# A pair sum that waits for a maximum, and written-out last steps, in a two-layer attention kernel

## The chip, the cores and the metric

The kernel runs on one core of a Trainium2 chip. Five engines work on their own instruction lists and meet through semaphores: TensorE (PE in the rows; its weight loads are PEld), VectorE (DVE), ScalarE (ACT), GpSimd (POOL) and SyncE (SP), which here only issues DMAs. The metric is the time of one execution on the device in microseconds.

## The reference, cut to what matters

32 sequences of 128 tokens with 128 features go through four stages, all in float32, each added to its input:

```python
x = x + _L0_xattn_ref(_layernorm(x), ctx_1024, ctx_1024, W_q, W_k, W_v, W_o)     # A: 16 heads of 8, rope
x = x + _L0_ffn_ref(_layernorm(x), norm_w, wq, keys, expert_down, expert_up)     # B: 1024 experts
x = x + _L1_xattn_ref(_layernorm(x), ctx_1024, Wq, bq, Wk, bk, Wv, bv, Wo, bo)   # C: 16 heads, keys by stride
x = x + _L1_ffn_ref(_layernorm(x), rhs)                                          # D: product in int8 steps
```

In B each of eight heads compares a token with two sets of 32 keys, takes the 16 largest sums of one key of either set, and weighs those experts by the positive part of the sum:

```python
s1, i1 = jax.lax.top_k(sim[0], K)
s2, i2 = jax.lax.top_k(sim[1], K)
all_scores = (s1[..., :, None] + s2[..., None, :]).reshape(B, T, HEADS, K * K)
final_scores, pk = jax.lax.top_k(all_scores, K)
hidden = jax.nn.gelu(jnp.einsum('btd,bthkd->bthk', x_norm, wd)) * jax.nn.relu(final_scores)
```

## The kernel before

A tile is one sequence: 128 tokens on the partitions. The weights are loaded and transposed once at the start (`turn`, `key_weights`, `turn_rhs`). After that the tiles run through the stages in a software pipeline written by hand: in step s every engine has a fixed list of pieces, each for the tile that is due there, for example the exponentials of A of tile s - 1 beside the expert weights of B of tile s - 3 and the stages C and D of still earlier tiles. The first steps are written out, and a loop over s does the others, up to the last tile's end, where `at` leaves out the tiles that don't exist. The order on an engine is the order of the calls; semaphores, each counted up by its producer, hold a piece until what it needs is there. On TensorE a `by` argument names the semaphore that frees the PSUM bank a piece writes.

The pieces that matter here:

- `largest(t, g)` (VectorE, L1165): maxima of A's scores of tile t, read from PSUM. The first call takes two groups of heads and counts `a_max` up by two, the second takes the third group, the third the fourth. ScalarE's `exps` (L762) wait for them, and TensorE's `weights` (L404) transpose what those wrote.
- `pair_sums(t, h)` (GpSimd, L980): for head h all 32 x 32 sums of one key of either set, from `b_sim` in SBUF to one of four buffers `b_sum`. Head 5 is the exception: `pair_sums_here` (VectorE, L1252) makes its sums, to `b_here`. So GpSimd makes seven per tile; the one for head 0 is called the first pair sum.
- `expert_weights(t, h)` (VectorE, L1269): compares the sums of head h with the token's threshold and keeps the sum or zero, `b_w`. It reads the sums twice and writes SBUF. It is called weight h in the prediction; weight 5 reads `b_here`.
- `pairs_of_largest`, `pairs_of_first`, `pairs_of_second` (GpSimd, L995, L1002, L1008): candidate sums for the threshold; the last waits for `b_rest` of VectorE. `roots` (GpSimd, L964) makes the reciprocal roots `rstd` for the normalisations.
- `experts` (TensorE, L466) adds the heads' weights up in PSUM (`H`); `weighted` (VectorE, L1276) multiplies them with the hidden activations to `b_cg`; `feed_forward` (L478) makes stage B's output of it.
- `warm(n, by)` (TensorE, L350): products of ones with ones into a part of `H` that nobody reads; here, dummy products.

In a step the first pair sum of tile s - 2 stands on GpSimd behind the pairs of the largest, and in front of the pairs of the first:

```python
at(s - 3, pair_sums, 7)
at(s - 2, pairs_of_largest)
at(s - 2, pair_sums, 0)
at(s - 2, pairs_of_first)
```

On VectorE the third group's maxima of tile s - 1 stand directly ahead of weight 5 of tile s - 3 and the fourth group's behind it.

Of the kernel before, what the change touches and what calls it, by code (L numbers as in the profile page):

```python
# [8 lines left out]
ACT = mybir.ActivationFunctionType  # L9
# [67 lines left out]
def build(nc, x, ctxt, wq0, wk0, wv0, wo0, norm_w, subq, keys, down, up,  # L77
# [36 lines left out]
    with ExitStack() as stack:  # L114
# [184 lines left out]
        def _(pe):  # L299
# [285 lines left out]
            warm(4, by=())  # L585
            warm(4, by=())
            warm(4, by=())
# [8 lines left out]
            scores(0, by=((), (), ("a_rope_ready", 1)))  # L596
# [3 lines left out]
            weights(0, 0, by=())  # L600
            weights(0, 1, by=("a_vready", 1))
            turn(4)
            weigh(0, 0, by=("a_ptcopy", 1))
            weights(0, 2, by=("a_exp", 3))
            weigh(0, 1)
            key_weights()
            weights(0, 3, by=("a_exp", 4))
            weigh(0, 2)
            warm(4, by=("tr_copied", 4))
            weigh(0, 3)  # L610
            turn(5)
            heads_back_a(0, by=("a_ptcopy", 3))
            turn(6)
            output_rows_a(0, by=("a_ptcopy", 2))
            warm(4, by=("tr_copied", 6))
            warm(4, by=("tr_copied", 6))
            output_a(0, by=("a_ht_ready", 1))
            warm(4, by=("tr_copied", 6))
            warm(4, by=("tr_copied", 6))
            turn(7)  # L620
            turn_rhs()
            rows_a(1, by=("a_ptcopy", 4))
            keys_c(0, by=("x1_ready", 1))
# [24 lines left out]
            output_a(1, by=("a_ht_ready", 2))
            warm(4, by=("bias_ready", 1))
            hidden(0, 1)  # L650
            rows_b(1, by=("a_o_ready", 2))
            similarities(1, by=("b_xst_ready", 2))
            rows_a(2, by=("a_ptcopy", 8))
            experts(0, 0, (0,))
            warm(4, by=("b_gelu", 2))
            project_a(2, by=("xct_ready", 3))
            warm(4, by=("b_gelu", 2))
            warm(4, by=("b_gelu", 2))
            values_a(2, by=("a_ot_ready", 2))
            warm(4, by=("b_gelu", 2))  # L660
            experts(0, 0, (1,))
            scores(2, by=(("a_exp", 6), ("b_here_ready", 2), ("a_rope_ready", 3)))
            keys_c(1, by=("x1_ready", 2))
            experts(0, 1)
            experts(0, 2)

            for s in range(5, STEPS):
# [42 lines left out]
                at(s - 4, experts, 2)  # L710

        @block.scalar
        def _(act):
# [181 lines left out]
            normalise_a(1)  # L895
            take_rows_a(1)
            take_rows_b(0)
            spread_keys_c(0)
            take_similarities(0)
            spread_keys_a(1)  # L900
            take_values_a(1)

            for s in range(5, STEPS):
# [33 lines left out]
                at(s - 4, spread_keys_c)  # L937

        @block.gpsimd
        def _(pool):  # L940
# [72 lines left out]
            roots(0)  # L1013
            rotated_a(1)
            pairs_of_largest(0)
            pairs_of_first(0)
            pair_sums(0, 0)
            pairs_of_second(0)
            pair_sums(0, 1)
            pair_sums(0, 2)  # L1020
            pair_sums(0, 3)
            roots(1)
            pair_sums(0, 4)
            rotated_a(2)
            pair_sums(0, 6)
            pairs_of_largest(1)
            pair_sums(0, 7)
            pair_sums(1, 0)
            pairs_of_first(1)
            pairs_of_second(1)  # L1030
            pair_sums(1, 1)
# [3 lines left out]
            roots(2)  # L1035
            rotated_a(3)
            pair_sums(1, 6)
# [5 lines left out]
            for s in range(5, STEPS):  # L1043
# [12 lines left out]
                at(s - 2, pairs_of_first)  # L1056

        @block.vector
        def _(dve):
# [304 lines left out]
            rotate_a(0)  # L1364
            turned(0)
            turned(1)
            largest(0, 0)
            turned(2)
            largest(0, 2)
            turned(3)  # L1370
            largest(0, 3)
            turned(4)
            scaled_keys()
            stats_a(1)
            turned(5)
            sums_a(0)
            heads_a(0)
            columns()
            turned(6)
            add_x1(0)  # L1380
            stats_b(0)
            mean_a(1)
            mean_b(0)
            variances(0)
            shifts(0)
            turned(7)
            quantised_rhs()
# [36 lines left out]
            largest(2, 3)
            expert_weights(0, 5)
            first_again(1)
            pairs_first(1)
            pairs_rest(1)
            expert_weights(0, 6)
            expert_weights(0, 7)  # L1430
            mean_a(3)
# [7 lines left out]
            add_x2(0)  # L1439
            add_x1(2)  # L1440
            stats_c(0)
            stats_b(2)
            mean_c(0)
            mean_b(2)
# [9 lines left out]
            mean_a(4)  # L1454
            largest(3, 0)
            first_again(2)
            top_rest(2)
            largest(3, 2)
            expert_weights(1, 5)
            largest(3, 3)  # L1460
# [3 lines left out]
            for s in range(5, STEPS):  # L1464
# [47 lines left out]


# [40 lines left out]
```

How the kernel before makes its waits and increments, by code:

```python
def wait(eng, sem, value):  # L72
    if value > 0:
        eng.wait_ge(sem, value)
# [11 lines left out]
    def early(eng, signal, value, t):  # L86
        if t < EARLY and value > 0:
            eng.wait_ge(S[signal], value)
# [11 lines left out]
    def freed(eng, by, *users):  # L101
        if by is not None:
            if by:
                eng.wait_ge(S[by[0]], by[1])
            return
        for signal, per, nth, t in users:
            if 0 <= t < TILES:
                eng.wait_ge(S[signal], per * t + nth)
                return
# [138 lines left out]
        @block.sync  # L251
# [26 lines left out]
            def store(t):  # L278
                sp.wait_ge(S["d_out_ready"], t + 1)
                sp.dma_start(out[t, :, :], d_out[:, t % NOUT, :]).then_inc(stored[t % NOUT], 16)
# [5 lines left out]
            at(1, load_x)  # L286
            at(1, load_ctx)
            for to, of in rest:
                sp.dma_start(to, of).then_inc(S["rest_loaded"], 16)
            for s in range(STEPS):
                at(s + 2, load_x)
                at(s - 8 + 1, store)
                at(s + 2, load_ctx)
            for i in range(NOUT):
                sp.wait_ge(stored[i], 16 * len(range(i, TILES, NOUT)))
# [1 line left out]
        @block.tensor  # L298
        def _(pe):
            pe.wait_ge(S["ones_ready"], 1)
            def first_turns():
                pe.wait_ge(S["setup_pool"], 4)
                pe.wait_ge(S["first_loaded"], FIRST_LOADED)
                for j in range(4):
                    last = pe.transpose(M0[:, j * P:(j + 1) * P], raw[:, WQ0 + j, :], ident)
                last.then_inc(S["first_tr"], 1)
```

## Time and profile before

| What | Value |
|---|---|
| Median of 3 runs | 1020.53 us (1016.77 to 1021.02) |
| The profiled execution's own time | 1022.34 us |
| Its span, first to last instruction | 1020.4 us |
| TensorE busy | 903.7 us (89%) |
| VectorE busy | 940.4 us (92%) |
| ScalarE busy | 730.8 us (72%) |
| GpSimd busy | 704.5 us (69%) |
| Mean granted TensorE clock | 0.953 |

Busy time counts an instruction from its start to its end, also where it stands still in between because another engine holds something that it needs. TensorE's products are pipelined, so its busy time says less than that of the others. The granted clock is a share of 2.4 GHz.

### The profile page before, as it was taken

The page shows a single profiled execution, that of the slowest core. Times are in us where ns is not written, and L with a number is a line of the kernel's source. Part 1 is how long each engine was busy: PE and PEld are TensorE (multiplying, and loading weights), DVE is VectorE, ACT ScalarE, POOL GpSimd, SP SyncE. Part 2 cuts the span into 40 slices and gives each one's busy share as a digit, 9 for nine tenths or more (in the row PEclk, how much of TensorE's full clock was granted, in tenths as well). Part 3 has the DMA queues.
Part 4 walks back from the last instruction along what each step waited for, and adds up shares of the span by engine and source line. Part 5 has one row for each costly group of instructions (what it writes and reads, how often), then busy time and mean ns, then how long its engine had stood idle before and what let it go on. Part 6 is the DMA issues. An engine that isn't in the chain of part 4 may idle for free.

```text
span 1020.4 us, 24245 instructions
## 1 busy us (share of the span) xinstructions
PE 903.7 (89%) x7424; PEld 730.5 (72%) x7424; DVE 940.4 (92%) x3459; ACT 730.8 (72%) x2274; POOL 704.5 (69%) x471
## 2 busy tenths in 40 slices
PE   7776889999999999998999999999999999999885
PEld 6555677777777777877777777777777787777774
DVE  3668998999999999999999999999999999989882
ACT  3444777878687778877787787877877777777453
POOL 1345777687677777877778778777787777767830
PEclk9889998999899999999999999999999999989895
DMA  5000000000000000000000000000000000000000
GB/s 150 6 6 4 4 6 7 10 9 9 9 2 9 10 9 9 9 10 9 3 8 9 10 9 10 9 9 5 6 10 9 10 9 7 4 2 4 4 4 11
DMA packets 20543, 11.20 MB, mean 11 GB/s; under 512 B 3904, under 2 KB 20160, under 8 KB 20288
## 3 DMA queue, kind: packets, MB, share of 16 engines
q1 hardware_dynamic: 19168, 8.08, 2.9%
q10 hardware_dynamic: 1248, 1.57, 0.5%
q8 instruction: 62, 1.02, 0.4%
q14 instruction: 65, 0.53, 0.2%
HBM read 7.54 MB, written 2.10 MB: 9 GB/s over the span
## 4 chain that ended last, share of the span: by engine, by line
DVE 43%; issue 30%; POOL 14%; PE 7%; ACT 5%; DVEq 0%; DMA 0%; ACTq 0%; POOLq 0%
DVE b_w L1269 14%; POOL b_sum L980 11%; DVE b_crest L1227 5%; DVE b_ctop L1233 4%; ACT a_kbd L753 3%; PE H L466 3%; DVE b_rest L1206 3%; DVE c_nmax L1299 3%; DVE a_nmax L1165 3%; DVE b_cg L1276 2%; POOL a_qkt L970 2%; DVE b_ctop L1220 2%; ACT a_p L762 1%; PE PT L415 1%; PE M L404 1%
## 5 line engine op out<-in xcount | busy, mean ns | idle before, releaser
L980 POOL TENSOR_TENSOR b_sum<-b_sim 128x1024 f32<-128x1024 f32 x224 | 493.2, 2218 | 101.4 <-DVE b_w L1269 101.4
L1269 DVE SCALAR_TENSOR_TENSOR b_w<-b_sum,b_thr 128x1024 f32<-128x1024 f32 x224 | 296.7, 1329 | 0.5 <-issue 0.3
L466 PE MATMUL H<-const,b_w 128*128 128x128 f32 x2048 | 280.6, 285 | 6.4 <-DVE b_w L1269 6.3
L466 PEld LDWEIGHTS H<-const,b_w 128*128 128x128 f32 x2048 | 237.1, 147 | 28.4 <-DVE b_w L1269 12.2
L849 ACT ACTIVATE c_p<-SC,c_nmax 128x128 f32<-128x128 f32 (+3 forms) x512 | 110.1, 332 | 42.8 <-DVE c_nmax L1299 42.7
L1008 POOL TENSOR_TENSOR b_cand<-b_rest,b_top 128x256 f32<-128x256 f32 x32 | 49.4, 1545 | 99.7 <-DVE b_rest L1206 99.7
L762 ACT ACTIVATE a_p<-M,a_nmax 128x128 f32<-128x128 f32 x256 | 75.2, 407 | 51.7 <-DVE a_nmax L1165 51.7
L1269 DVE SCALAR_TENSOR_TENSOR b_w<-b_here,b_thr 128x1024 f32<-128x1024 f32 x32 | 90.0, 2814 | 0.0
L964 POOL TENSOR_TENSOR rstd<-variance,neghalf 128x4 f32<-128x4 f32 (+3 forms) x37 | 34.4, 930 | 76.6 <-DVE variance L1141 74.5
L731 ACT ACT_TABLE_LOAD x64 | 82.1, 1283 | 1.1
L404 PE MATMUL M<-const,a_p 128*128 128x128 f32 x256 | 44.6, 301 | 42.1 <-ACT a_p L762 42.0
L762 ACT ACTIVATE a_p<-SC,a_nmax 128x128 f32<-128x128 f32 x256 | 69.4, 382 | 2.9 <-DVE a_nmax L1165 2.9
L404 PEld LDWEIGHTS M<-const,a_p 128*128 128x128 f32 x256 | 29.4, 150 | 55.6 <-ACT a_p L762 50.0
L457 PE MATMUL H<-b_xst,down_t 128*128 128x128 f32 x512 | 67.9, 276 | 0.0
L478 PE MATMUL M<-up_sb,b_cg 128*128 128x128 f32 x512 | 64.7, 281 | 0.0
L457 PEld LDWEIGHTS H<-b_xst,down_t 128*128 128x128 f32 x512 | 62.1, 191 | 0.0
L478 PEld LDWEIGHTS M<-up_sb,b_cg 128*128 128x128 f32 x512 | 61.7, 197 | 0.4 <-DVE b_cg L1276 0.2
L995 POOL TENSOR_TENSOR b_cand<-b_top 128x64 f32<-128x64 f32 (+1 forms) x96 | 58.8, 637 | 3.9 <-DVE b_top L1200 3.9
L1227 DVE MATCH_REPLACE8 b_crest<-b_ctop,b_cand 128x94 f32<-128x94 f32 x256 | 58.0, 236 | 0.0
L415 PE MATMUL PT<-a_pt,a_v 128*32 128x128 f32 x1024 | 57.3, 299 | 0.1
L1276 DVE TENSOR_TENSOR b_cg<-H,b_g 128x512 f32<-128x512 f32 x64 | 43.3, 677 | 12.5 <-PE H L466 12.5
L388 PE MATMUL SC<-a_kbd,a_qkt 32*128 32x512 f32 x128 | 36.1, 639 | 20.1 <-ACT a_kbd L753 17.9
(169 smaller groups left out, 2118.6 us busy)
## 6 DMA issues: line engine op xcount, KB each, us to landing
a_x<-in_x_dram SPq DMA_DIRECT2D x32, 64.0 KB, 2.1
out_dram<-d_out SPq DMA_DIRECT2D x32, 64.0 KB, 1.7
a_ctx<-in_ctx_dram SPq DMA_DIRECT2D x64, 8.0 KB, 1.6
raw<-in_L_ffn_wq_dram ACTq DMA_DIRECT2D x1, 1024.0 KB, 5.9
a_ctx<-in_ctx_dram SPq DMA_DIRECT2D x32, 32.0 KB, 1.9
a_ctx<-in_ctx_dram SPq DMA_DIRECT2D x32, 16.0 KB, 1.7
raw<-n_L_ffn_expert_down_dram SPq DMA_DIRECT2D x1, 512.0 KB, 4.9
up_sb<-in_L_ffn_expert_up_dram SPq DMA_DIRECT2D x1, 512.0 KB, 5.0
```

What stands on the lines that cost most here:

```text
L404: last = pe.transpose(weights_a_at[g][:, j * P:(j + 1) * P], a_p[:, g, j * P:(j + 1) * P], ident)
L415: last = pe.matmul(heads_a_at[32 * j:32 * j + 32, g * P:(g + 1) * P], a_v[:, t % 2, h, :], a_pt[:, g, j * P:(j + 1) * P], start=True, stop ...
L457: last = pe.matmul(H[:, c * P:(c + 1) * P], down_t[:, c, :], b_xst[:, t % 2, :], start=True, stop=True)
L466: last = pe.matmul(H[:, c * P:(c + 1) * P], b_w[:, h % NW, c * P:(c + 1) * P], ident, start=(h == 0 and c % 4 == 0), stop=(h == EH - 1), i ...
L478: last = pe.matmul(ffn_at, b_cg[:, t % 2, c * P:(c + 1) * P], up_sb[:, c, :], start=(c == 0), stop=(c == EC - 1))
L731: act.activation(unused[:, to:to + 1], neghalf[:, 0:1], function)
L762: last = act.activation(a_p[:, g, j * P:(j + 1) * P], scores_a_at[g][:, j * P:(j + 1) * P], ACT.Exp, bias=a_nmax[:, t % 2, h:h + 1])
L849: last = act.activation(c_p[:, g, OFF1[c]:OFF1[c] + NK1[c]], SC[:, sc:sc + NK1[c]], ACT.Exp, bias=c_nmax[:, t % 2, c, g:g + 1])
L980: pool.tensor_tensor(b_sum[:, (len(THERE) * t + k) % NS, :].rearrange("p (i j) -> p i j", j=NKEY), b_sim[:, t % 2, 2 * h, :].unsqueeze(2). ...
L1227: last = dve.match_replace(b_crest[:, h, :], b_ctop[:, h, 0:8], b_cand[:, h, 0:NCAND], LOW)
L1269: dve.scalar_tensor_tensor(b_w[:, h % NW, :], of, b_thr[:, t % 2, h:h + 1], of, ALU.is_ge, ALU.mult)\
L1276: dve.tensor_tensor(b_cg[:, t % 2, lo:hi], H[:, lo:hi], b_g[:, t % 2, lo:hi], ALU.mult)\
```

## The change

There are three parts.

First, `pair_sums` for head 0 waits for one more thing: the third group's maxima of the next tile (or, where there is none, all maxima). It holds from tile 5 on.

```diff
                 if k == 0:
                     pool.wait_ge(S["b_sim_ready"], t + 1)
 
+                    wait(pool, S["a_max"], min(GROUPS * (t + 1) + 3, GROUPS * TILES) if t > 4 else 0)
+
                 q = k - NS if k >= NS else k - NS + len(THERE)
```

Second, the first steps stand in another order on TensorE, ScalarE, GpSimd and VectorE. On TensorE:

```diff
-            warm(4, by=())
-            warm(4, by=())
-            warm(4, by=())
             first_turns()
             warm(4, by=())
             warm(4, by=())
             rows_a(0, by=("first_ready", 1))
             project_a(0, by=("xct_ready", 1))
+            warm(4, by=())
+            warm(4, by=())
             turn(0)
+            warm(4, by=())
+            scores(0, by=((), (), ("a_rope_ready", 1)))
+            warm(4, by=())
             values_a(0, by=())
+            warm(4, by=())
             turn(1)
...
+            output_rows_a(0, by=("a_ptcopy", 2))
+            warm(4, by=("tr_copied", 4))
+            warm(4, by=("tr_copied", 4))
+            output_a(0, by=("a_ht_ready", 1))
             key_weights()
...
+            rows_b(0, by=("a_o_ready", 1))
+            rows_a(1, by=("a_ptcopy", 4))
             turn(5)
...
+            similarities(0, by=("b_xst_ready", 1))
             turn(6)
```

and on ScalarE, where `exps` of tile 0 now stand together:

```diff
+            take_values_a(0)
             exps(0, 0)
-            take_values_a(0)
             exps(0, 1)
+            exps(0, 2)
+            exps(0, 3)
             take_weights(0, 0)
-            exps(0, 2)
             take_weights(0, 1)
             take_weights(0, 2)
-            exps(0, 3)
             take_weights(0, 3)
```

Third, the loop ends with step 31 on all four engines, and the steps from 32 on are written out piece by piece, in an order of their own, on TensorE with dummy products among them:

```diff
-            for s in range(5, STEPS):
+            for s in range(5, 32):
...
+            output_c(30, by=("c_o_ready", 31))
+            warm(4, by=("b_cg_ready", 64))
+            product_d(29, by=("c_ot_ready", 31))
+            warm(4, by=("b_cg_ready", 64))
+            weights_c(31, 0, by=("x3_ready", 31))
+            warm(4, by=("b_cg_ready", 64))
+            weights_c(31, 1, by=("d_yqt_ready", 30))
...
+            warm(4, by=("b_cg_ready", 64))
+            output_c(31, by=("c_o_ready", 32))
+            warm(4, by=("b_cg_ready", 64))
+            warm(4, by=("b_cg_ready", 64))
+            warm(4, by=("b_cg_ready", 64))
+            warm(4, by=("b_cg_ready", 64))
+            rows_d(30, by=("c_ptcopy", 64))
+            product_d(30, by=("c_ot_ready", 32))
```

On VectorE the written-out end has, among others:

```diff
+            expert_weights(31, 1)
+            expert_weights(31, 2)
+            expert_weights(31, 3)
+            largest_c(30)
+            expert_weights(31, 4)
```

The order of the instructions shows three places. On GpSimd, in a step of the loop, with the semaphores that an instruction waits for, before:

```order
L970 TENSOR_TENSOR a_qkt<-a_rope 128x256 [waits a_score,a_rope_ready]
L980 TENSOR_TENSOR b_sum<-b_sim 128x1024 [waits b_w_ready]
L995 TENSOR_TENSOR b_cand<-b_top 128x8x14 [waits b_c2,b_t1]
L995 TENSOR_TENSOR b_cand<-b_top 128x8x8 x2
L980 TENSOR_TENSOR b_sum<-b_sim 128x1024 [waits b_w_ready,b_sim_ready]
L1002 TENSOR_TENSOR b_cand<-b_sim,b_top 128x8x32
L1008 TENSOR_TENSOR b_cand<-b_rest,b_top 128x8x32 [waits b_t2]
```

and in the changed kernel (the lines' numbers are higher by some 380):

```order
L1350 TENSOR_TENSOR a_qkt<-a_rope 128x256 [waits a_score,a_rope_ready]
L1362 TENSOR_TENSOR b_sum<-b_sim 128x1024 [waits b_w_ready]
L1377 TENSOR_TENSOR b_cand<-b_top 128x8x14 [waits b_c2,b_t1]
L1377 TENSOR_TENSOR b_cand<-b_top 128x8x8 x2
L1362 TENSOR_TENSOR b_sum<-b_sim 128x1024 [waits b_w_ready,a_max,b_sim_ready]
L1384 TENSOR_TENSOR b_cand<-b_sim,b_top 128x8x32
L1390 TENSOR_TENSOR b_cand<-b_rest,b_top 128x8x32 [waits b_t2]
```

The order is the same, and the first pair sum has one more semaphore to wait for, `a_max`.

On TensorE, in the first tile's attention: L404 transposes its weights, L415 weighs the values, L321 turns stage B's weights, L329 is `key_weights`, L423 to L434 are the attention's output, L350 are the dummies. Before:

```order
L415 MATMUL PT<-a_pt,a_v 32x128 x4
L404 MATMUL M<-const,a_p 128x128 x4
L415 MATMUL PT<-a_pt,a_v 32x128 x4
L329 MATMUL H<-wt 128x32 x16
L404 MATMUL M<-const,a_p 128x128 x4
L415 MATMUL PT<-a_pt,a_v 32x128 x4
L350 MATMUL H<-ones 128x128 x2
L415 MATMUL PT<-a_pt,a_v 32x128 x4
L321 MATMUL H<-const,raw 128x128 x4
L423 MATMUL M<-const,a_ht 128x128 x4
L321 MATMUL H<-const,raw 128x128 x4
L429 MATMUL B<-const,a_o 128x128
```

and in the changed kernel:

```order
L404 MATMUL B<-const,a_p 128x128 x4
L404 MATMUL M<-const,a_p 128x128 x8
L415 MATMUL PT<-a_pt,a_v 32x128 x16
L321 MATMUL H<-const,raw 128x128 x4
L350 MATMUL H<-ones 128x128 x2
L423 MATMUL M<-const,a_ht 128x128 x4
L350 MATMUL H<-ones 128x128 x4
L429 MATMUL B<-const,a_o 128x128
L350 MATMUL H<-ones 128x128 x4
L434 MATMUL PT<-wt,a_ot 128x128
L329 MATMUL H<-wt 128x32 x16
L440 MATMUL M<-const,b_xs 128x128
```

The 16 products of `key_weights` have moved from the middle of the attention to behind its output, and `rows_b` (L440) follows them at once.

On TensorE at the very end: the last tile's stage C (L552 and L554 weigh the values, L563 to L569 are the output) and stage D (L576, L583). Before:

```order
L552 MATMUL B<-c_va,c_pt 128x9
L554 MATMUL B<-c_vb,c_pt 128x27
L563 MATMUL PT<-const,c_o 128x128
L576 MATMUL M<-const,d_yr 128x128
L568 MATMUL B<-wt,c_ot 128x128
L569 MATMUL B<-attn_bias,ones 128x128
L583 MATMUL PT<-rhs_q,d_yqt 128x128
L576 MATMUL M<-const,d_yr 128x128
L583 MATMUL PT<-rhs_q,d_yqt 128x128
```

and in the changed kernel:

```order
L552 MATMUL B<-c_va,c_pt 128x9
L554 MATMUL B<-c_vb,c_pt 128x27
L350 MATMUL H<-ones 128x128 x2
L563 MATMUL PT<-const,c_o 128x128
L350 MATMUL H<-ones 128x128 x2
L568 MATMUL B<-wt,c_ot 128x128
L569 MATMUL B<-attn_bias,ones 128x128
L350 MATMUL H<-ones 128x128 x8
L576 MATMUL M<-const,d_yr 128x128
L583 MATMUL PT<-rhs_q,d_yqt 128x128
L576 MATMUL M<-const,d_yr 128x128
L583 MATMUL PT<-rhs_q,d_yqt 128x128
```

Twelve dummies now stand among the last tile's products, eight of them in a row ahead of stage D, and tile 30's stage D (the first L576 and L583 of the four) stands behind the last output instead of around it.

## Rows read from the trace of the kernel before

**Rows 1.** Stretches: span, busy time by engine, granted clock, DMA.
```profile
0.00:124.30 124.30, 93.37 (x716) 73.80 (x717) 87.65 (x314) 62.16 (x182) 54.56 (x60) 0.92 0.12 35
124.30:914.80 790.50, 724.94 (x6129) 585.91 (x6128) 773.75 (x2885) 612.99 (x1916) 595.49 (x378) 0.98 0.03 8
914.80:996.70 81.90, 71.78 (x534) 60.83 (x534) 72.83 (x236) 48.06 (x152) 53.36 (x31) 0.92 0.02 4
996.70:1020.40 23.70, 13.62 (x49) 9.92 (x49) 6.19 (x25) 7.60 (x28) 1.10 (x2) 0.50 0.03 9
```

**Rows 2.** VectorE's waits, 210 to 914 us: total, times, longest.
```profile
DVE b_cg L1276 <- PE H L466: 9.5, 6, 2.3
```

**Rows 3.** Instructions on b_here: duration min/median/max in ns.
```profile
L1269 DVE SCALAR_TENSOR_TENSOR b_w<-b_here,b_thr x32: 1260/3006/3015, 78.5 to 983.4; 128x1024 f32<-128x1024 f32 x32
```

**Rows 4.** Timeline of VectorE in one step: start, duration, instruction.
```profile
541.94 1.28 DVE L1269 SCALAR_TENSOR_TENSOR b_w<-b_sum,b_thr 128x1024 f32<-128x1024 f32 x1
...
544.61 1.46 DVE L1269 SCALAR_TENSOR_TENSOR b_w<-b_sum,b_thr 128x1024 f32<-128x1024 f32 x1
...
546.19 0.67 DVE L1165 TENSOR_REDUCE a_nmax<-M 128x4 f32<-128x512 f32 x1
546.78 3.01 DVE L1269 SCALAR_TENSOR_TENSOR b_w<-b_here,b_thr 128x1024 f32<-128x1024 f32 x1
...
551.18 1.26 DVE L1269 SCALAR_TENSOR_TENSOR b_w<-b_sum,b_thr 128x1024 f32<-128x1024 f32 x1
...
563.88 1.27 DVE L1269 SCALAR_TENSOR_TENSOR b_w<-b_sum,b_thr 128x1024 f32<-128x1024 f32 x1
```

**Rows 5.** Timeline of GpSimd in that step, with its idle time before.
```profile
541.96 3.02 POOL L980 TENSOR_TENSOR b_sum<-b_sim 128x1024 f32<-128x1024 f32 x1 [1.31 <-DVE b_w L1269]
544.94 1.90 POOL L995 TENSOR_TENSOR b_cand<-b_top 128x112 f32<-128x112 f32 x3
546.81 1.91 POOL L980 TENSOR_TENSOR b_sum<-b_sim 128x1024 f32<-128x1024 f32 x1
548.67 1.61 POOL L1002 TENSOR_TENSOR b_cand<-b_sim,b_top 128x256 f32<-128x256 f32 x1
553.82 1.61 POOL L1008 TENSOR_TENSOR b_cand<-b_rest,b_top 128x256 f32<-128x256 f32 x1 [3.53 <-DVE b_rest L1206]
555.38 5.66 POOL L980 TENSOR_TENSOR b_sum<-b_sim 128x1024 f32<-128x1024 f32 x3
561.13 1.01 POOL L964 TENSOR_TENSOR rstd<-variance,neghalf 128x4 f32<-128x4 f32 x1
563.97 4.82 POOL L980 TENSOR_TENSOR b_sum<-b_sim 128x1024 f32<-128x1024 f32 x2 [1.83 <-DVE b_w L1269]
```

**Rows 6.** Timelines of TensorE and ScalarE in that step.
```profile
551.78 0.63 PE L404 MATMUL M<-const,a_p 128*128 128x128 f32 x4 [1.43 <-ACT a_p L762]
...
550.50 1.14 ACT L762 ACTIVATE a_p<-M,a_nmax 128x128 f32<-128x128 f32 x4 [1.78 <-DVE a_nmax L1165]
```

**Rows 7.** Stretches around the same place one step later (columns as rows 1).
```profile
575.62:580.25 4.63, 3.51 (x37) 2.03 (x35) 4.63 (x13) 2.85 (x10) 3.49 (x3) 1.00 0.00 0
580.30:583.70 3.40, 3.09 (x19) 2.41 (x20) 3.40 (x19) 1.54 (x4) 1.06 (x1) 0.50 0.02 7
```

**Rows 8.** Start: timelines of TensorE and ScalarE; projections from the chain that ended last.
```profile
22.74 3.76 PE L329 MATMUL H<-wt 128*128 128x32 f32 x32
...
37.12 1.61 PE M L367 x8
...
40.47 0.60 ACT L724 ACTIVATE b_sim<-M 128x512 f32<-128x512 f32 x1 [1.88 <-PE M L447]
```

**Rows 9.** End: timelines of VectorE and TensorE.
```profile
975.49 4.92 DVE L1269 SCALAR_TENSOR_TENSOR b_w<-b_sum,b_thr 128x1024 f32<-128x1024 f32 x2
...
969.87 0.60 PE L540 MATMUL M<-const,c_p 128*128 128x128 f32 x4
...
1005.18 1.12 PE L540 MATMUL M<-const,c_p 128*128 128x128 f32 x4
```

More of the change, by code:

```diff
@@ new lines, in _ @@
+            weigh_c(26, 0, by=("c_ptcopy", 53))
+            rows_b(29, by=("x2_ready", 28))
+            similarities(29, by=("b_xst_ready", 30))
+            rows_a(30, by=("c_ptcopy", 54))
+            weigh_c(26, 1)
+            project_a(30, by=("xct_ready", 31))
+            rows_c(27, by=("d_out_ready", 25))
+            hidden(28, 1)
+            output_rows_c(26, by=("c_xt_ready", 28))
+            rows_d(25, by=("a_rope_ready", 31))
+            queries_c(27, by=("b_here_ready", 30))
@@ L1041, in _ @@
             pair_sums(2, 0)
-            for s in range(5, STEPS):
+            for s in range(5, 32):
                 at(s - 3, pairs_of_second)
@@ L1462, in _ @@
             expert_weights(1, 6)
-            for s in range(5, STEPS):
+            for s in range(5, 32):
                 at(s - 4, expert_weights, 7)
@@ new lines, in _ @@
+            threshold(29)
+            expert_weights(29, 0)
+            inverse_d(26)
+            expert_weights(29, 1)
+            result(25)
+            pair_sums_here(30, 5)
+            sums_c(27)
+            heads_c(27)
+            factor_d(26)
+            rotate_a(31)
+            top_first(30)
+            expert_weights(29, 2)
+            expert_weights(29, 3)
+            largest(31, 0)
+            add_x3(27)
+            expert_weights(29, 4)
+            first_again(30)
+            expert_weights(29, 5)
@@ new lines, in _ @@
+            largest(31, 2)
+            expert_weights(29, 6)
+            largest(31, 3)
+            stats_d(27)
+            mean_d(27)
+            top_rest(30)
+            expert_weights(29, 7)
+            pairs_first(30)
+            largest_c(28)
+            weighted(29, 0)
+            sums_a(31)
+            heads_a(31)
+            weighted(29, 1)
+            pairs_rest(30)
+            amax_d(27)
+            add_x2(29)
+            add_x1(31)
+            stats_c(29)
+            stats_b(31)
@@ new lines, in _ @@
+            mean_c(29)
+            mean_b(31)
+            variances(31)
+            pairs_second(30)
+            shifts(31)
+            threshold(30)
+            expert_weights(30, 0)
+            scale_d(27)
+            expert_weights(30, 1)
+            inverse_d(27)
+            result(26)
+            expert_weights(30, 2)
+            factor_d(27)
+            pair_sums_here(31, 5)
+            sums_c(28)
+            heads_c(28)
+            expert_weights(30, 3)
+            top_first(31)
@@ new lines, in _ @@
+            threshold(31)
+            variances(32)
+            expert_weights(31, 0)
+            shifts(32)
+            amax_d(28)
+            scale_d(28)
+            result(27)
+            sums_c(29)
+            heads_c(29)
+            inverse_d(28)
+            factor_d(28)
+            expert_weights(31, 1)
[3 more added lines that the diff above has]
+            expert_weights(31, 4)
+            expert_weights(31, 5)
+            expert_weights(31, 6)
@@ new lines, in _ @@
+            expert_weights(31, 7)
+            add_x3(29)
+            stats_d(29)
+            weighted(31, 0)
+            mean_d(29)
+            weighted(31, 1)
+            add_x2(31)
+            stats_c(31)
+            mean_c(31)
+            variances(33)
+            shifts(33)
+            amax_d(29)
+            result(28)
+            scale_d(29)
+            sums_c(30)
+            inverse_d(29)
+            heads_c(30)
+            factor_d(29)
+            largest_c(31)
+            add_x3(30)
@@ new lines, in _ @@
+            result(29)
+            stats_d(30)
+            sums_c(31)
+            mean_d(30)
+            heads_c(31)
+            variances(34)
+            amax_d(30)
+            scale_d(30)
+            add_x3(31)
+            inverse_d(30)
+            stats_d(31)
+            factor_d(30)
+            mean_d(31)
+            variances(35)
+            amax_d(31)
+            scale_d(31)
+            inverse_d(31)
+            factor_d(31)
+            result(30)
+            result(31)
```

584 lines of the change are left out of this document (498 added, 86 removed).

## The prediction, on record before the changed kernel ran

> **What bounds the kernel now.** I read the table of stretches first. From 124.30 to 914.80 us, which is the loop over tiles, VectorE is busy for 773.75 of 790.50 us (98%), TensorE for 724.94, GpSimd for 595.49 [rows 1]. So the loop costs what VectorE's own list costs, and only what shortens that list can shorten it. Between 210 and 914 us its single large wait is for TensorE in front of the product `b_cg`: 9.5 us, in six places [rows 2].
>
> Then I looked for VectorE instructions that take longer than they need. `expert_weights` on `b_here` (the sixth of eight weights, called weight 5 here) runs in 1.26 us at best and in 3.01 at the median of its 32 [rows 3]; weights 1 and 3, of the same size, take 1.27 and 1.28. The two timelines of one step say why. Weight 5 starts at 546.78 and the first pair sum of the next tile at 546.81; the pair sum runs its usual 1.91, weight 5 takes 3.01 [rows 4, 5]. Weight 3 shows the reverse: it starts at 541.94 and runs 1.28, while the pair sum that starts at 541.96 takes 3.02. One of the two is shut out until the other has finished. The meeting at 546.78 is not chance. Weight 4 runs from 544.61 to 546.07; behind it VectorE has only short work and the reduce at 546.19, and GpSimd the three small sums that began at 544.94 and that weight 4 held up. Both engines thus start from the same end, and the median of rows 3 shows that it recurs in nearly every step.
>
> Last, the price of the stall downstream. The fourth maximum of the scores stands behind weight 5 and comes late, ScalarE's exponentials wait 1.78 for it, and TensorE stands for 1.43 us [rows 6]. In the stretches around one such stand the granted clock is 1.00 (2.4 GHz) before and 0.50 (1.2 GHz) after [rows 7]: TensorE had just stood, and the fall begins within the last microsecond of the stand. The six waits of rows 2 follow such falls.
>
> **The wait, step by step.** The order on every engine in the loop stays; SyncE's list, and with it every DMA, is the same throughout. In the loop the wait concerns the first pair sums of tiles 5 to 29, so weight 5 of tiles 4 to 28: 25 steps. The pair sum now also needs the third maximum of the next tile's scores, the reduce that ends at 546.86, and weight 5 stands right behind that reduce on VectorE. What a pair sum does when a semaphore lets it go is in the rows: released by weight 0, it starts at 563.97, 0.09 after weight 1 (563.88, 1.27 long), and is the one shut out [rows 4, 5]. With the same latency of about 0.08 it would start at 546.94, 0.16 after weight 5. So weight 5 falls to 1.27: 3.01 - 1.27 = 1.74 off the list.
>
> The Trainium skill, "SBUF — State Buffer", section "SBUF: two separate sides", says that GpSimd and a VectorE instruction with two SBUF inputs share one port pair, and that whichever starts first holds it for its whole instruction. The trace agrees with the whole-instruction part (3.01 and 3.02). It disagrees with "first" if start stamps are meant: 546.78 lies before 546.81 and loses. By the rule the new 0.16 also decides for weight 5, which gives the same 1.74; that 0.03 did not is why I do not give this certainty.
>
> Part comes back at weight 6. The pair sum is now shut out until 548.05 and ends 1.77 later, as the one at 541.96 did behind weight 3 (543.22 to 544.98): 549.82. Weight 6 comes 1.39 after weight 5's end (549.79 to 551.18 in the rows), at 549.44, so 0.38 before the pair sum ends. Weight 4 today stands in exactly this place (544.61 against 544.98) and takes 1.46 instead of 1.26. I charge 0.20: net 1.54 per step.
>
> Queued behind the waiting pair sum on GpSimd are the pairs of the first, the pairs of the second, three more pair sums and then `roots`, for whose result VectorE's shift waits. The pair sum ends 1.1 later than today and the pairs of the first, shut out by weight 6, at about 551.4 (0.5 behind it, as today behind weight 5: 550.28 against 549.79). The pairs of the second need `b_rest` and start today at 553.82 when it comes; 1.54 earlier is 552.28. GpSimd is still in time by 0.8 (today it idles 3.53 there), and from that point its queue hangs on VectorE as now. It is tight: today the three pair sums end at 561.04 and `roots` starts at 561.13 [rows 5]. If that cover were gone, each microsecond late costs VectorE one.
>
> TensorE does not become the bound by this: its stand of 1.43 closes entirely (the exponentials could start at 548.76, end at 549.90, and TensorE is free at 550.35), which moves its list by 1.43 against VectorE's 1.54.
>
> So 25 x 1.54 = 38.5 us. The stand that the fall of the clock begins in is gone too; of the 9.5 us after such falls I take 7 (between 0, if the sparse work alone lets the clock fall, and 9.5).
>
> **The start.** Up to 124.30 VectorE idles 124.30 - 87.65 = 36.65 us. The key weights' products (3.76 on TensorE at 22.74) stand in the middle of tile 0's attention and move behind its output; the similarities move ahead of tile 1's projections (1.61) [rows 8]. Tile 0's copy to `b_sim`, at 40.47 today, so loses both from its chain, 5.4; at their new place the key weights lie beside tile 0's second normalisation, of which I let 0.4 show (an estimate). VectorE has the same work behind it as before, so I take 5 for the whole start. Bounds: a loss of 2 (all four groups of exponentials now stand ahead of tile 0's first copy, and one group takes 1.14 [rows 6]), and a gain of 12, a third of the idle time.
>
> **The end.** From 914.80 to 996.70 VectorE idles 9.07 us; two weights of tile 31 take 4.92 instead of 2.5 against pair sums [rows 9], and tile 29's weight 5 loses 1.74 as above: 13.2 to be had. The new list puts work of the third attention between tile 31's weights; I take 5, since that work now also delays the last weights. From 996.70 on the granted clock is 0.50 throughout [rows 1]: four transposes take 1.12, and 0.60 at 1.00 [rows 9]. The dummy products fill just this stretch. At 1.00 TensorE's 13.62 us there would shrink by 6.3; half of it lies on the chain that ends last, so 3. Together 8. Bounds: 19.5 if everything comes; a loss of 2 if the dummies, standing ahead of real products, only cost (eight in a row before the last transposes: twice 1.2 at the row's 0.60 per four, hidden only while the last normalisation runs).
>
> **Sum.** 38.5 + 7 + 5 + 8 = 58.5 off the profiled execution's own 1022.34 (span 1020.40): 963.8. The runs' median, 1020.53, lies 1.8 below that execution, so 962.
>
> **Rivals.**
> The pair stays with GpSimd: the order at weight 5 is not decided by the wait, because 0.16 is as little as 0.03 was. For it: start stamps have misled here. Against it: both pair sums of rows 5 that a weight's semaphore released (541.96 and 563.97) were shut out. Then only the start and end change: 1020.5 - 13 = 1007.5.
>
> The pair is given back: the pairs of the first follow the pair sum without a gap and take the pair ahead of weight 6, as the pair sum itself does today at 546.81 behind a GpSimd instruction. For it: that one case. Against it: weight 4. The price is their own length, about 0.55 (1.61 less the time shut out), on top of the 0.20: 1.0 per step, 25 us; with 7 + 13, 975.5.
>
> Slower: the clock. TensorE is sparsely used just ahead of the stand (3.51 of 4.63 us in rows 7), the dummies stand only at both ends, and if this alone let the clock fall in every step, each fall would cost 2.3, the longest of rows 2, in front of `b_cg`. 25 x 2.3 = 57.5; against 38.5 + 9.5 without the falls of today that is 9.5 slower, 1030, if start and end give nothing. From 21 such falls on (27, if the ends give their 13) the change does not pay. Against it: today 19 of the 25 steps show no such wait, even with the stand.
>
> **How the numbers follow.** Forecast 0.80, with 950 to 976 as its own range (the clock's 0 to 9.5, the start's and the end's bounds, not all at once). Stays with GpSimd 0.08, given back 0.09, clock 0.03. The range 947 to 986 takes in the first and the third and leaves about 0.17 outside. A difference under 0.5%, 5 us, cannot be told from none here. Faster: the first three cases, less a little for each rival's own spread, 0.95; same 0.02; slower 0.03.
>
> **What would show it.** Weight 5 at 1.27 in tiles 4 to 28 and still 3.0 in tiles 2 and 3; the first pair sum at about 3.0 instead of 1.91, starting about 0.16 after weight 5; weight 6 at 1.46; the distance from weight 0 of one tile to that of the next 27.3 instead of 28.8; no 1.43 stand of TensorE before the third attention group's transposes, and few clock falls in the loop; granted clock near 1.00 at the end. Wrong would be weight 5 still at 3.0, a new VectorE wait for `rstd` at the shift, or waits in front of `b_cg` beyond the six.

## The result and the profile after

The changed kernel takes 960.78 us (median of 4 runs, 960.21 to 968.29), the kernel before, run beside it, 1020.77 (4 runs): ratio 0.9436, 95% interval 0.9383 to 0.9489. Run again beside further runs of the kernel before it took 960.63 (6 runs), ratio 0.941 [0.9386, 0.9435]. Each ratio below is to the kernel before, as it ran beside that experiment. The forecast was 962. The profiled execution took 960.21 with a span of 958.20.

The table of stretches after, cut at the same places of the program as [rows 1] (weight 0 of tile 2, weight 0 of tile 29, the work behind the product `c_o` of tile 30). A row gives the stretch and its length, then the busy time and the number of instructions of TensorE, its weight loads, VectorE, ScalarE and GpSimd, then the granted clock and the DMA's share and GB/s:

```profile
0.00:116.30 116.30, 88.57 (x737) 71.90 (x737) 84.95 (x314) 61.92 (x182) 54.85 (x60) 0.99 0.13 37
116.30:858.90 742.60, 710.37 (x6125) 576.64 (x6124) 735.10 (x2885) 612.25 (x1915) 619.01 (x378) 1.00 0.03 8
858.90:938.80 79.90, 70.80 (x579) 59.91 (x581) 71.94 (x236) 49.31 (x152) 55.06 (x31) 0.99 0.02 5
938.80:958.20 19.40, 15.97 (x87) 13.60 (x85) 5.92 (x25) 7.67 (x27) 1.09 (x2) 0.76 0.04 11
```

The start is 8.0 us shorter, the loop 47.9, the two last stretches together 6.3; that is the 62.2 between the two spans. In the loop VectorE is still busy for 99% of the time: the bound is the same, its list is shorter.

Weight 5, all 32 of them, beside [rows 3], and all that VectorE waits for from 190 to 858 us (total, times, longest), beside [rows 2]:

```profile
L1686 DVE SCALAR_TENSOR_TENSOR b_w<-b_here,b_thr x32: 1268/1271/3012, 74.0 to 925.5; 128x1024 f32<-128x1024 f32 x32
```

```profile
DVE variance L1558 <- DVE mean_var L1611: 0.4, 1, 0.4
DVE a_nmax L1582 <- issue: 0.2, 1, 0.2
```

The median fell from 3.01 to 1.27; 3.0 is left in tiles 2 and 3 alone, which the wait doesn't cover. The waits in front of `b_cg` are gone from this window. Ahead of it one is left, in the step of tile 3, behind a fall of the clock at 162.7.

One step, VectorE first (the answer to [rows 4]), then GpSimd ([rows 5]), then TensorE and ScalarE ([rows 6]):

```profile
514.91 1.46 DVE L1686 SCALAR_TENSOR_TENSOR b_w<-b_sum,b_thr 128x1024 f32<-128x1024 f32 x1
516.49 0.67 DVE L1582 TENSOR_REDUCE a_nmax<-M 128x4 f32<-128x512 f32 x1
517.08 1.27 DVE L1686 SCALAR_TENSOR_TENSOR b_w<-b_here,b_thr 128x1024 f32<-128x1024 f32 x1
518.36 0.65 DVE L1582 TENSOR_REDUCE a_nmax<-M 128x4 f32<-128x512 f32 x1
518.94 0.88 DVE L1637 MAX8 b_ctop<-b_cand 128x8 f32<-128x38 f32 x8
519.74 1.46 DVE L1686 SCALAR_TENSOR_TENSOR b_w<-b_sum,b_thr 128x1024 f32<-128x1024 f32 x1
```

```profile
515.24 1.90 POOL L1377 TENSOR_TENSOR b_cand<-b_top 128x112 f32<-128x112 f32 x3
517.29 2.83 POOL L1362 TENSOR_TENSOR b_sum<-b_sim 128x1024 f32<-128x1024 f32 x1
520.08 1.61 POOL L1384 TENSOR_TENSOR b_cand<-b_sim,b_top 128x256 f32<-128x256 f32 x1
522.57 1.60 POOL L1390 TENSOR_TENSOR b_cand<-b_rest,b_top 128x256 f32<-128x256 f32 x1 [0.88 <-DVE b_rest L1623]
524.13 5.65 POOL L1362 TENSOR_TENSOR b_sum<-b_sim 128x1024 f32<-128x1024 f32 x3
529.88 1.01 POOL L1344 TENSOR_TENSOR rstd<-variance,neghalf 128x4 f32<-128x4 f32 x1
```

```profile
520.58 0.66 PE L404 MATMUL M<-const,a_p 128*128 128x128 f32 x4
```

```profile
519.05 1.14 ACT L969 ACTIVATE a_p<-M,a_nmax 128x128 f32<-128x128 f32 x4
```

Weight 5 starts at 517.08 behind the third maximum and runs 1.27. The pair sum that this maximum releases starts at 517.29, is shut out until 518.35, where weight 5 ends, and itself ends at 520.12. Weight 6 comes at 519.74, 0.38 before that end, and takes 1.46. The fourth maximum now follows weight 5 at 518.36, the exponentials at 519.05 have no wait in front, and neither have the transposes at 520.58, which stood for 1.43 before.

### The profile page after: what moved, and what is told of

Same layout as the page of the kernel before. It is cut to its first block, busy times and chain, and to the rows that moved or that the text cites. A ratio compares the mean times of both kernels' runs of the same rounds, so it can differ in the third digit from the quotient of the medians.

```text
span 958.2 us, 24445 instructions
## 1 busy us (share of the span) xinstructions
PE 885.7 (92%) x7524; PEld 722.1 (75%) x7524; DVE 897.9 (94%) x3459; ACT 731.1 (76%) x2274; POOL 730.0 (76%) x471
## 4 chain that ended last, share of the span: by engine, by line
DVE 51%; issue 22%; POOL 13%; PE 8%; ACT 4%; DVEq 0%; DMA 0%; ACTq 0%; POOLq 0%
DVE b_w L1686 16%; POOL b_sum L1362 10%; DVE b_crest L1644 5%; DVE b_ctop L1650 4%; DVE b_rest L1623 4%; DVE c_nmax L1716 4%; DVE a_nmax L1582 3%; ACT a_kbd L960 3%; DVE b_ctop L1637 3%; DVE b_cg L1693 2%; POOL a_qkt L1350 2%; PE H L350 2%; PE H L466 1%; DVE x L1699 1%; DVE d_st L1740 1%
## 5 line engine op out<-in xcount | busy, mean ns | idle before, releaser
L1362 POOL TENSOR_TENSOR b_sum<-b_sim 128x1024 f32<-128x1024 f32 x224 | 519.5, 2335 | 120.9 <-DVE b_w L1686 112.0
L1686 DVE SCALAR_TENSOR_TENSOR b_w<-b_sum,b_thr 128x1024 f32<-128x1024 f32 x224 | 299.7, 1342 | 0.5 <-PE H L466 0.2
L466 PE MATMUL H<-const,b_w 128*128 128x128 f32 x2048 | 269.3, 277 | 1.7 <-DVE b_w L1686 0.9
L466 PEld LDWEIGHTS H<-const,b_w 128*128 128x128 f32 x2048 | 226.8, 142 | 22.9 <-issue 15.7
L1344 POOL TENSOR_TENSOR rstd<-variance,neghalf 128x4 f32<-128x4 f32 (+3 forms) x37 | 35.5, 959 | 55.9 <-DVE variance L1558 53.4
L478 PE MATMUL M<-up_sb,b_cg 128*128 128x128 f32 x512 | 62.7, 276 | 0.4 <-DVE b_cg L1693 0.4
L415 PE MATMUL PT<-a_pt,a_v 128*32 128x128 f32 x1024 | 54.5, 287 | 0.3
L1617 DVE MAX8 b_top<-b_sim 128x8 f32<-128x32 f32 x512 | 50.5, 178 | 2.9 <-ACT b_sim L931 2.9
L960 ACT ACTIVATE a_kbd<-a_qkt,const 128x128 f32<-128x128 f32 x128 | 40.9, 392 | 12.0 <-POOL a_qkt L1350 11.4
L554 PE MATMUL B<-c_vb,c_pt 128*128 128x27 f32 x256 | 49.3, 273 | 0.0
L404 PE MATMUL M<-const,a_p 128*128 128x128 f32 x256 | 42.0, 287 | 7.8 <-ACT a_p L969 7.8
```

The source lines that it names most:

```text
L415: last = pe.matmul(heads_a_at[32 * j:32 * j + 32, g * P:(g + 1) * P], a_v[:, t % 2, h, :], a_pt[:, g, j * P:(j + 1) * P], start=True, stop ...
L466: last = pe.matmul(H[:, c * P:(c + 1) * P], b_w[:, h % NW, c * P:(c + 1) * P], ident, start=(h == 0 and c % 4 == 0), stop=(h == EH - 1), i ...
L478: last = pe.matmul(ffn_at, b_cg[:, t % 2, c * P:(c + 1) * P], up_sb[:, c, :], start=(c == 0), stop=(c == EC - 1))
L960: last = act.activation(a_kbd[:, t % 2, j, :], a_qkt[:, t % 2, P:2 * P], ACT.Copy, scale=hmask[:, j:j + 1])
L1362: pool.tensor_tensor(b_sum[:, (len(THERE) * t + k) % NS, :].rearrange("p (i j) -> p i j", j=NKEY), b_sim[:, t % 2, 2 * h, :].unsqueeze(2). ...
L1686: dve.scalar_tensor_tensor(b_w[:, h % NW, :], of, b_thr[:, t % 2, h:h + 1], of, ALU.is_ge, ALU.mult)\
```

## The experiments

**The wait alone.** The kernel before with the one line:

```diff
+                    wait(pool, S["a_max"], min(GROUPS * (t + 1) + 3, GROUPS * TILES) if t > 4 else 0)
```

> The kernel before with the wait alone. Theory (the wait hands the port pair to weight 5, and by closing TensorE's stand keeps its clock): the loop costs what it costs in the changed kernel, 47.9 us less than before, start and end as before: about 973. Weight 5 at 1.27 in tiles 4 to 28, the first pair sum 2.83, no wait of VectorE in front of b_cg in those tiles. Rival (the new order of start or end is needed for it, or carries the gain): over 985.

Measured: 969.33 (4 runs), the kernel before beside it 1018.97; ratio 0.9527 [0.9499, 0.9554]. Weight 5 over all tiles, and VectorE's wait for TensorE in front of `b_cg` between 130 and 860 us:

```profile
L1271 DVE SCALAR_TENSOR_TENSOR b_w<-b_here,b_thr x32: 1264/1270/3009, 78.3 to 932.1; 128x1024 f32<-128x1024 f32 x32
```

```profile
DVE b_cg L1278 <- PE H L466: 0.9, 1, 0.9
```

The line gives all of the loop's gain by itself: its loop takes 741.13, the step (from weight 0 of one tile to that of the next) 27.29, and the one wait left is in tile 3. The start takes 125.27, as in the old order. The end takes 103.38 instead of 105.57, which was not expected: the line also frees weight 5 of tile 29 (3.00 to 1.27), which lies behind the loop, and that step is 1.54 shorter (28.83 to 27.29). 49.6 us of the change are this line's.

**The order and the dummies alone.** The changed kernel without that line.

> The changed kernel without the wait. Theory: start 8.0 and end 6.3 us better as in the changed kernel's trace, the loop as before with weight 5 at 3.0 and six or seven falls of the clock: 1020.8 - 14.3 = 1006. Rival (what the start and end seem to give needs the shorter loop): 1012 to 1021.

Measured: 1010.13 (4 runs), ratio 0.9924 [0.9896, 0.9953]. Weight 5, and VectorE's wait for TensorE in front of `b_cg` between 130 and 860 us:

```profile
L1685 DVE SCALAR_TENSOR_TENSOR b_w<-b_here,b_thr x32: 1265/3010/3021, 75.0 to 977.2; 128x1024 f32<-128x1024 f32 x32
```

```profile
DVE b_cg L1692 <- PE H L466: 12.1, 7, 2.3
```

The start is 117.33 and the end 99.12, near the changed kernel's 116.32 and 99.30. The loop is the old one, 792.01, 1.5 longer than in the trace of the kernel before; all of it has eight such waits, 12.3 us in total (seven and 11.9 before). The time is 4 us above what was expected. The trace shows 1.5 of it in the loop and 1.0 at the start; the rest is not explained. The two parts add up: 0.9527 times 0.9924 is 0.9455, against 0.9436 and 0.941 together.

**Filling TensorE's stand.** The kernel before with four dummy products ahead of the transposes that stand for 1.43, the rest as it was:

```diff
+            def fill(t, n):
+                for _ in range(n):
+                    pe.matmul(B0[:, 0:P], ones[:, :], ones[:, :], start=True, stop=True)
...
+                at(s - 3, fill, 4)
```

> The kernel before with four dummy products on TensorE ahead of the third attention group's second transposes, into a bank that is free there: they fill about 1.06 of the 1.43 us stand and nothing else changes. Theory (the stand makes the clock fall): weight 5 stays at 3.01 and the step at 28.8, but the granted clock stays 1.00 through the loop, VectorE's waits of 9.5 + 2.3 us in front of b_cg go: about 1009. Rival (the falls come from something else in the step): they stay, 1020 or a little above.

Measured: 1011.04 (6 runs), ratio 0.9923 [0.9893, 0.9953]. A stretch that holds the whole loop, which runs from 121.21 to 899.94 (columns as in the table above):

```profile
116.00:950.00 834.00, 787.29 (x6738) 639.44 (x6737) 828.11 (x3090) 646.90 (x2030) 637.08 (x404) 1.00 0.03 8
```

Weight 5 is still 3.01 and the step 28.83, yet the granted clock is 1.00 throughout, there is no wait in front of `b_cg`, and the loop takes 778.73, 11.75 less. So the falls need the stand, and do not come from the sparse work around it alone; and their price is separate from weight 5's.

**Half a pair sum.** The kernel before, with the first pair sum from tile 5 on reduced to its first 512 of 1024 elements (the other half of these sums is not made):

```diff
+                n = NKEY // 2 if k == 0 and t > 4 else NKEY
...
-                    b_sum[:, (len(THERE) * t + k) % NS, :].rearrange("p (i j) -> p i j", j=NKEY),
...
+                    b_sum[:, (len(THERE) * t + k) % NS, 0:n * NKEY].rearrange("p (i j) -> p i j", j=NKEY),
...
```

> The kernel before; from tile 5 on GpSimd makes only the first half (512 of 1024) of the first pair sum of a tile, the other half is left as it was. Theory (weight 5 is shut out for exactly as long as the pair sum holds the ports): the pair sum 0.97 instead of 1.91, weight 5 of tiles 4 to 28 about 0.94 shorter, 2.07, the step 27.9, about 997 in all with the falls of the clock as they come. Rival 1 (a fixed cost of the meeting): weight 5 stays 3.0. Rival 2 (the two share bandwidth): weight 5 falls by half of that, 2.5, and the half sum is itself longer than 0.97.

Measured: 989.02 (one run). VectorE, GpSimd and TensorE in one step:

```profile
366.18 2.15 DVE L1270 SCALAR_TENSOR_TENSOR b_w<-b_here,b_thr 128x1024 f32<-128x1024 f32 x1
```

```profile
366.20 1.05 POOL L981 TENSOR_TENSOR b_sum<-b_sim 128x512 f32<-128x512 f32 x1
```

```profile
370.32 0.63 PE L404 MATMUL M<-const,a_p 128*128 128x128 f32 x4 [0.57 <-ACT a_p L762]
```

The pair sum is 0.86 shorter (1.91 to 1.05) and so is weight 5 (3.01 to 2.15): what the pair sum loses in length, weight 5 loses too. With either length weight 5 is longer than its 1.27 by 0.17 less than the pair sum runs. The time is 8 below the 997 expected. TensorE's stand shrinks to 0.57 as well, and every fall of the clock in the loop but tile 3's vanishes: the loop is 30.9 shorter, 21.3 of it from 25 steps of 27.97 instead of 28.82, and the rest is about what the falls cost before. The four kernels side by side: how long TensorE stood over the whole run, and how often, until ScalarE delivered `a_p` (before; filled; half sum; changed). In a step of the loop a stand is 1.43, 0.35, 0.57 and, in the changed kernel, none:

```profile
  ACT a_p L762: 47.3, 37
```

```profile
  ACT a_p L768: 13.9, 34
```

```profile
  ACT a_p L762: 24.1, 37
```

```profile
  ACT a_p L969: 11.4, 13
```

**The wait from tile 3 on.** The changed kernel with two more tiles covered, the version that the rows above suggest:

```diff
-                    wait(pool, S["a_max"], min(GROUPS * (t + 1) + 3, GROUPS * TILES) if t > 4 else 0)
+                    wait(pool, S["a_max"], min(GROUPS * (t + 1) + 3, GROUPS * TILES) if t > 2 else 0)
```

> The changed kernel with the wait from tile 3 on instead of tile 5, so that weight 5 of tiles 2 and 3 is covered too. Theory: both at 1.27 instead of 3.0, net 1.54 each, and the one fall of the clock left in the loop (at 162.7 us, 2.3 us) goes: 5.4 us less than the changed kernel, about 955.5. Rival (the first steps have slack that takes it up): the same as the changed kernel.

Measured: 957.74 (6 runs, 955.65 to 958.79), ratio 0.9384 [0.9361, 0.9407]; the changed kernel beside it 960.63 (957.02 to 961.76). The loop's stretch:

```profile
116.00:853.30 737.30, 707.39 (x6125) 574.49 (x6124) 732.11 (x2885) 612.27 (x1915) 621.00 (x378) 1.00 0.03 9
```

Weight 5 of tiles 2 and 3 takes 1.27, and the loop is 5.3 shorter than in the first trace of the changed kernel. In a second trace of the changed kernel the fall in tile 3 didn't occur (loop 740.38), and against that one it is 3.1, twice 1.54. So the 2.3 for that fall, part of the 5.4 expected, are not always there to be had. By the medians this is the fastest version run, 2.9 below the changed kernel, though the intervals of the two ratios overlap.

**No dummies at the end.** The changed kernel without the 20 `warm` calls in the steps that are written out.

> The changed kernel without the 20 calls for dummy products in the written-out steps (40 products). Theory (they keep the clock up where little is left to do): the granted clock falls for good some 10 us earlier, at about 937, products, scores and values of the last tile take twice as long, 3 us more: 964. Rival (they stand ahead of real products and give back what they bring): within 1 us of the changed kernel, or faster.

Measured: 966.46 (4 runs), ratio 0.9471 [0.9441, 0.9501]: the dummies are worth some 5.8. From weight 0 of tile 29 to the end of weight 7 of tile 31, and from there to the end of the span, in the kernel before, the changed one, and this one:

```profile
914.80:987.10 72.30, 63.54 (x468) 53.62 (x469) 67.74 (x219) 41.75 (x125) 52.66 (x30) 0.91 0.01 4
987.10:1020.40 33.30, 21.85 (x118) 17.14 (x116) 11.28 (x44) 13.92 (x53) 1.81 (x3) 0.64 0.03 9
```

```profile
858.90:929.20 70.30, 62.10 (x514) 52.37 (x514) 67.77 (x220) 44.59 (x137) 54.35 (x30) 1.00 0.01 4
929.20:958.20 29.00, 24.67 (x150) 21.15 (x150) 10.09 (x42) 12.39 (x42) 1.80 (x3) 0.82 0.04 10
```

```profile
857.60:933.10 75.50, 65.29 (x482) 55.22 (x482) 67.44 (x219) 44.64 (x137) 52.54 (x30) 0.89 0.01 4
933.10:962.30 29.20, 20.40 (x102) 15.61 (x102) 10.14 (x43) 12.15 (x42) 1.80 (x3) 0.67 0.03 10
```

The dummies earn their time ahead of the last weight, 75.50 against 70.30, not behind it, 29.20 against 29.00. Without them the clock falls at 891.7 and 919.0, and VectorE stands for scores:

```profile
926.98 1.35 DVE L1696 TENSOR_REDUCE c_nmax<-SC 128x4 f32<-128x512 f32 x4 [2.38 <-PE SC L526]
```

The new order gains 4.1 behind the last weight (33.30 to 29.20), with or without dummies, and loses 3.2 ahead of it (72.30 to 75.50) if they are left out. Single traces differ here: in the second trace of the changed kernel, dummies and all, the clock fell at 915.1, ahead of the last weight, and its end took 100.42 instead of 99.30.

**The fourth maximum instead of the third.** In the changed kernel:

```diff
-GROUPS * (t + 1) + 3
+GROUPS * (t + 1) + 4
```

> The changed kernel with the wait for the fourth maximum instead of the third. Theory (what counts is which weight the pair sum meets, not only that it comes later): weight 5 stays 1.27, the pair sum starts behind the reduce after it and holds the ports 1.91 us, weight 6 is shut out for 1.3 of it and takes 2.4 instead of 1.46: 0.94 per step, 23.5 us, about 984. Rival (any release behind weight 5 is as good): 961.

Measured: 982.65 (4 runs), ratio 0.9628 [0.9595, 0.9661]. VectorE and GpSimd:

```profile
358.00 1.27 DVE L1686 SCALAR_TENSOR_TENSOR b_w<-b_here,b_thr 128x1024 f32<-128x1024 f32 x1
359.29 0.65 DVE L1582 TENSOR_REDUCE a_nmax<-M 128x4 f32<-128x512 f32 x1
...
360.66 2.40 DVE L1686 SCALAR_TENSOR_TENSOR b_w<-b_sum,b_thr 128x1024 f32<-128x1024 f32 x1
```

```profile
360.07 1.91 POOL L1362 TENSOR_TENSOR b_sum<-b_sim 128x1024 f32<-128x1024 f32 x1 [2.00 <-issue]
361.94 1.62 POOL L1384 TENSOR_TENSOR b_cand<-b_sim,b_top 128x256 f32<-128x256 f32 x1
```

The pair sum keeps clear of weight 5 and then holds weight 6 for 1.13 (2.40 instead of 1.27). The step takes 28.23, so some 60% of the 1.54 gained in it is lost again. The pair sum has to be put where a weight holds it, not merely later.

**The second maximum.** The same line with `+ 2`, so that the count is reached before the reduce ahead of weight 5.

> The changed kernel with the wait for the second maximum (the first reduce of a tile's scores) instead of the third. Theory (the wait works only by moving the pair sum behind the start of weight 5): the second maximum is long there when GpSimd comes to the pair sum, weight 5 stays at 3.0 in all tiles, and the clock falls as without the wait: as the kernel with the new order alone, 1010. Rival (an own semaphore wait in front of the pair sum, met or not, costs it the ports): 961.

Measured: 1009.4 (9 runs), ratio 0.9898 [0.987, 0.9926], the same as the kernel without the wait (1010.13, 0.9924). VectorE and GpSimd:

```profile
362.22 3.01 DVE L1686 SCALAR_TENSOR_TENSOR b_w<-b_here,b_thr 128x1024 f32<-128x1024 f32 x1
```

```profile
362.24 1.91 POOL L1362 TENSOR_TENSOR b_sum<-b_sim 128x1024 f32<-128x1024 f32 x1
```

A wait that is over when GpSimd comes to it does nothing. What counts is the 0.2 by which the third maximum moves the pair sum behind weight 5.

**The charge at weight 6.** The version from tile 3 on, with the search for the remaining candidates (`top_rest`) ahead of weight 6, so that weight 6 comes when the pair sum is done:

```diff
-                at(s - 3, expert_weights, 6)
                 at(s - 2, top_rest)
+                at(s - 3, expert_weights, 6)
```

> The changed kernel with the wait from tile 3 on, and in the loop VectorE's match-replaces of top_rest ahead of weight 6 instead of behind it. Theory (weight 6 pays 0.2 because the pair sum still holds the ports when it comes): 1.37 us later it meets no pair sum and takes 1.27; the pairs of the second then meet weight 6 instead of weight 7 and are shut out there; 0.2 per step off, 27 steps, 5 us less than 957.7: 952.5. Rival (the pairs of the second, released earlier, take the ports between weights 6 and 7): weight 7 takes up to 0.5 more, 0.3 per step on, 966.

Measured: 959.48 (6 runs), ratio 0.941 [0.9374, 0.9445]; against the version from tile 3 on (957.74), no gain. VectorE's weights 6 and 7 (one row for both), and GpSimd:

```profile
328.36 2.84 DVE L1686 SCALAR_TENSOR_TENSOR b_w<-b_sum,b_thr 128x1024 f32<-128x1024 f32 x2
```

```profile
328.52 1.60 POOL L1390 TENSOR_TENSOR b_cand<-b_rest,b_top 128x256 f32<-128x256 f32 x1 [0.47 <-DVE b_rest L1623]
330.08 6.63 POOL L1362 TENSOR_TENSOR b_sum<-b_sim 128x1024 f32<-128x1024 f32 x3
```

Weight 6 falls to 1.27, but weight 7 behind it now meets the pairs of the second and rises to 1.65; the step is 27.36 against 27.29 and the loop 739.30 against 737.31. The 0.20 is more than given back one instruction later.

## Why the prediction was right

| term | predicted | measured |
|---|---|---|
| 25 steps | 38.5 | 38.5 (28.82 to 27.28 each) |
| falls of the clock in the loop | 7 | 9.4 (what the steps leave of 47.9) |
| start | 5 | 8.0 |
| end | 8 | 6.3 |
| sum | 58.5 | 62.2 |

Three of the four terms were off, two too small and one too large, so part of the close sum is luck. The medians lie nearer than the traces do: they differ by 60.0, since the traced execution of the kernel before (1022.34) ran above its median and that of the changed kernel (960.21) below its own.

**The wait.** The step held in each of its numbers. The pair sum starts 0.21 behind weight 5 (0.16 was the estimate) and takes 2.83 (3.0); weight 5 takes 1.27, weight 6 1.46; GpSimd still idles 0.88 ahead of the pairs of the second (0.8) and comes to `roots` in time. That the pair sum is what lengthens weight 5 is shown by the half sum, and that the wait acts by order alone by the second and the fourth maximum. The rivals fall: the pair does not stay with GpSimd (weight 5 is 1.27), the pairs of the first do not get ahead of weight 6 (1.46, not 2.0), and no fall of the clock came in a covered step. A like case exists nevertheless: with `top_rest` moved, the pairs of the second, shut out by weight 6, run ahead of weight 7 and hold it.

By the Trainium skill, "SBUF — State Buffer", section "SBUF: two separate sides", the first to start keeps the shared ports for its whole instruction. At 0.21 apart the trace agrees, and at 0.02 (362.22 against 362.24) the earlier stamp loses, as it did before. The section names VectorE instructions with two SBUF inputs; the eight MAX8 at 518.94, with one, take 0.88 beside the pair sum, as in the kernel before, where most ran with no GpSimd instruction beside them; that agrees too.

**The clock in the loop.** The value taken was 7 of 9.5, since sparse work alone might have brought some falls; all of it came, and the filled stand shows that the stand was a condition. It is not the only one: 19 of the 25 steps had the same stand and no such wait.

**The start.** The term was too small. VectorE's idle time fell by 5.3, from 36.65 to 31.35, near the 5 predicted, and tile 0's copy to `b_sim` from 40.47 to 34.41 (35.5 was expected):

```profile
34.41 0.60 ACT L931 ACTIVATE b_sim<-M 128x512 f32<-128x512 f32 x1 [1.31 <-PE M L447]
```

What was not counted is VectorE's busy time: 87.65 to 84.95, with the same 314 instructions. Part of it is a shut-out weight: tile 0's weight 4 took 2.55 and takes 1.27. The start also varies from run to run, 121.2 to 125.3 over four traces in the old order and 114.8 to 119.9 over eight in the new, so the 3 us of error may be partly this spread; the two means, 124.0 and 116.8, are 7.2 apart.

**The end.** The total was near, its two halves were not. The order was to bring 5, and by itself it brought 0.9 (105.57 in the kernel before, 104.69 without dummies). Weight 5 of tile 29 came as forecast (3.00 to 1.34), but most of the other shut-out weights only moved: all 24 weights of tiles 29 to 31 take 37.3 in the kernel before and 34.8 in the changed one. Two of tile 31 are still long:

```profile
919.80 2.93 DVE L1686 SCALAR_TENSOR_TENSOR b_w<-b_sum,b_thr 128x1024 f32<-128x1024 f32 x1
923.91 1.67 DVE L1686 SCALAR_TENSOR_TENSOR b_w<-b_sum,b_thr 128x1024 f32<-128x1024 f32 x1
```

The dummies were to bring 3 by holding the clock from the product `c_o` of tile 30 on. They brought 5.4 (104.69 to 99.30), ahead of the last weight; behind it the clock fell all the same, at 937.5 for 10.2 us and from 958.0 on. The step that was wrong is "the dummy products fill just this stretch": the stretch I had in view did get shorter, from 23.70 to 19.40, but without the dummies it takes 19.60, at a granted clock of 0.50 against 0.76:

```profile
942.70:962.30 19.60, 12.46 (x44) 9.07 (x43) 5.92 (x25) 7.42 (x27) 1.10 (x2) 0.50 0.04 11
```

So the order did that, and the half of TensorE's saved time that was put on the chain of this stretch is not on it: the higher clock is worth 0.2 there, not 3. And the two halves are not separate: the new order makes the end's weights depend more on TensorE's scores, and it takes the dummies to keep that from costing.

**What stays open.** Why of two instructions 0.02 apart weight 3 wins and weight 5 loses. Weight 3 meets a GpSimd that had been idle for a semaphore. Weight 5 meets one that by its row was still in the three small sums (544.94 and 1.90 long, so to 546.84), with the pair sum close behind; no run separated these. Open too is why the clock fell in some steps with the stand of 1.43 and not in the others.

## What to carry to other kernels

When one form of instruction has a minimum far below its median, look for its partner on the other engine at the same start: a wait that moves the partner by two tenths of a microsecond, onto an event that ends just ahead of the victim, can hand the stall to the engine with room. Check what follows both of them: the stall reappears at the next meeting (0.20 at weight 6, 1.13 with the wait one event later, 0.38 at weight 7). And when a small stall vanishes, count what hung on it: here 9 us of clock falls went with a stand of 1.43.

## What the runs showed that I had not expected

A semaphore set by a VectorE reduce reached the waiting GpSimd 0.13 us after the reduce's end (517.16 to 517.29). A VectorE instruction that has been waiting goes ahead of GpSimd's next one, where it waited for 0.37 or more (weight 4 at 544.61, weight 6 at 519.74, weight 7 with `top_rest` moved); weight 5 at 546.78, 0.06 before the small sums' end, did not. In the run with the fourth maximum weight 6 takes its turn between 360.07's pair sum and the sum at 361.94, which shows 1.62 where it takes 0.63 undisturbed (327.42, with `top_rest` ahead of weight 6). The falls of the clock vanished already when the stand was cut to 0.57 (0.35 with the dummies in it), not only when it was closed. And at the end the dummies' gain lies ahead of the last weight (75.50 to 70.30), and next to none of it beside the last products (29.20 to 29.00).
